# Two graph layers in fp32 on one core: fewer fp32 blocks late, a third pair of split buffers, another lift, landing and opening

### What is the reference?

```python
# layer 0
msg  = x @ W + B
sens = exp(-(1/adj - 1)**2 / 0.5)
x = layernorm(x + where(adj < 1, sens, 0) @ msg)
# layer 1: a hyperbolic layer on the ball of curvature 1
h = proj(mobius_matvec(weight, x));  h = proj(mobius_add(h, proj(expmap0(bias))))
t = adj @ logmap0(h)                       # the second pass over adj
h = proj(expmap0(t));  y = proj(expmap0(relu(logmap0(h))))
out = layernorm(x + y)
```

### Which lines change?

- The late rows from 1 on keep one fp32 block (the fifth) in place of the second, fifth and eighth, and `pair_hi` and `pair_lo` have three buffers, not two. By the tables 110 blocks of the 133 are split, 85 before. The scratch that the program reserves for software DMA is set to 2048, and `NSTAGE` goes from 4 to 3.
- The lift transposes with `eye` in place of multiplying by `center`; mean and variance come from `bn_stats` and `bn_aggr`, and `x1` is written by four `tensor_scalar` (subtract, multiply).
- The landing has its mean and variance by the same statistics. ScalarE's square and two wide operations on VectorE go; four `scalar_tensor_tensor` scale and add in one. It has ten stages, twelve before.
- Opening: the first block's logarithm stands ahead of the bias norm on ScalarE, the second block is loaded before `x_cols`, the fold of the weights moves into row 0 of layer 0, and the first `x_in` load waits for a block.
- Rows of `x` are numbered so that each partition's four rows lie together in DRAM: `x1_dram` and `out` are moved in pieces of 2 KB. `adj` is permuted on the host to match, in blocks of the same form.

```diff
-NSTAGE = 4
+NSTAGE = 3
-NS = 2
+NS = 3
-WHOLE = (1, 4, 7)
+WHOLE = (4,)
-LAND_VECTOR = (3, 9, 10, 12, 14, 15, 16, 17, 18, 20, 22, 23)
-LAND_SCALAR = (8, 11, 13, 19, 21)
+LAND_VECTOR = (4, 9, 10, 12, 14, 16, 16, 17, 20, 21)
+LAND_SCALAR = (9, 12, 13, 19)
-LAND_TENSOR = 4
+LAND_TENSOR = 2
...
-    x1_blocks = x1_dram.rearrange("(n t p) f -> n p t f", t=T, p=P)
-    out_blocks = out.rearrange("(n t p) f -> n p t f", t=T, p=P)
+    out_blocks = out.rearrange("(n p t) f -> n p t f", p=P, t=T)
...
             load(0, 0)
             for dst, src in ((w0_sb, w0), (b0_sb, b0), (b1_sb, b1)):
                 sp.dma_start(dst, src).then_inc(small_loaded, 16)
+            load(0, 1)
             for i in range(4):
...
-                if i < 3:
-                    load(0, i + 1)
+                if i < 2:
+                    load(0, i + 2)
...
+            pool.wait_ge(l0_done, 1)
             pool.dma_start(x_in[:, :, :], x_blocks[0]).then_inc(xin_loaded, 16)
...
             logs(0)
+            bias_norm()
+            inverses(0)
             logs(1)
-            inverses(0)
...
                 if k == 4:
                     dve.wait_ge(o_turned, i + 1)
-                    mark(v.tensor_copy(row[:, :, :], turned[:, :, :]))
+                    for t in range(T):
+                        ins = v.bn_stats(stats[:, t, :], turned[:, t, :])
+                    mark(ins)
                 if k == 5:
                     after_mark()
-                    link(v.tensor_tensor(sq[:, :, :], row[:, :, :], row[:, :, :], ALU.mult))
-                    v.tensor_reduce(q(4), sq[:, :, :], AX, ALU.add).then_inc(var_ready, 1)
+                    for t in range(T):
+                        ins = v.bn_aggr(moments[:, t, :], stats[:, t, :])
+                    ins.then_inc(var_ready, 1)
...
                 if k == 11:
-                    v.tensor_tensor(row[:, :, :], row[:, :, :], wide(3), ALU.mult).then_inc(x1_ready, 1)
+                    for t in range(T):
+                        ins = v.tensor_scalar(row[:, t, :], turned[:, t, :], moments[:, t, 0:1], s[:, 3, t:t + 1],
+                                              ALU.subtract, ALU.mult)
+                    ins.then_inc(x1_ready, 1)
...
                 if stage == 6:
                     after_mark()
-                    link(v.tensor_tensor(x1_t[:, :, :], x1_t[:, :, :], wide(18), ALU.mult))
                     dve.wait_ge(y_xin_loaded, (i + 1) * 16)
                     if i > 0:
                         dve.wait_ge(out_stored, i * 16)
-                    mark(v.tensor_tensor(row[:, :, :], x1_t[:, :, :], x_in[:, :, :], ALU.add))
+                    for t in range(T):
+                        ins = v.scalar_tensor_tensor(row[:, t, :], x1_t[:, t, :], s[:, 18, t:t + 1], x_in[:, t, :],
+                                                     ALU.mult, ALU.add)
+                    ins.then_inc(y_sum_ready, 1)
                 if stage == 7:
-                    after_mark()
-                    link(v.tensor_reduce(q(3), row[:, :, :], AX, ALU.add))
-                    mark(v.tensor_scalar(q(1), q(3), -1.0 / P, None, ALU.mult))
-                if stage == 8:
-                    after_mark()
-                    v.tensor_tensor(row[:, :, :], row[:, :, :], wide(1), ALU.add).then_inc(y_dev_ready, 1)
-                if stage == 9:
-                    dve.wait_ge(dev_sq_ready, i + 1)
-                    v.tensor_reduce(q(0), sq[:, :, :], AX, ALU.add).then_inc(y_var_ready, 1)
-                if stage == 10:
-                    dve.wait_ge(y_rstd_ready, i + 1)
-                    refined_rstd()
-                if stage == 11:
-                    v.tensor_tensor(row[:, :, :], row[:, :, :], wide(3), ALU.mult).then_inc(y_ready, 1)
+                    dve.wait_ge(y_sum_ready, i + 1)
+                    for t in range(T):
+                        ins = v.bn_stats(stats[:, t, :], row[:, t, :])
+                    link(ins)
+                    for t in range(T):
+                        ins = v.bn_aggr(moments[:, t, :], stats[:, t, :])
+                    ins.then_inc(y_var_ready, 1)
...
-                    mm(turned[:, t, :], o_t[:, t, :], center_sb[:, :], start=True, stop=True)
+                    nc.tensor.transpose(turned[:, t, :], o_t[:, t, :], eye_sb[:, :])
...
-        "adj": adj.reshape(NB, BLK, NB, T, P).transpose(0, 2, 4, 3, 1),
+        "x_cols": x.reshape(NB, P, T, P).transpose(3, 0, 2, 1).reshape(P, N),
+        "adj": adj.reshape(NB, P, T, NB, P, T).transpose(0, 3, 4, 5, 2, 1).reshape(NB, NB, P, T, BLK),
...
-    nc = bacc.Bacc("TRN2", target_bir_lowering=False, num_devices=1)
+    nc = bacc.Bacc("TRN2", target_bir_lowering=False, num_devices=1, dynamic_dma_scratch_size=2048)
-    x1_dram = nc.dram_tensor("x1_rows", (N, P), mybir.dt.float32).ap()
+    x1_dram = nc.dram_tensor("x1_rows", (NB, P, T, P), mybir.dt.float32).ap()
```

More of the change, by code:

```diff
@@ L136 @@
 PRE_LINKS = 8
-LIFT_LINKS = 27
+LIFT_LINKS = 26
 def gnn_kernel(nc, x_cols, adj, w0, b0, w1, w1_cols, b1, eye, center, x1_dram, part_dram, out):
@@ L181, in gnn_kernel @@
         s = sb("s", [P, 32, T])
+        stats = sb("stats", [P, T, 6])
+        moments = sb("moments", [P, T, 2])
         with ExitStack() as first:
@@ L260, in gnn_kernel @@
         relu_sq_ready = sem("relu_sq_ready")
-        y_dev_ready = sem("y_dev_ready")
-        dev_sq_ready = sem("dev_sq_ready")
+        y_sum_ready = sem("y_sum_ready")
         y_norms_ready = sem("y_norms_ready")
@@ L362, in store_x1 @@
                 pool.wait_ge(x1_ready, i + 1)
-                pool.dma_start(x1_blocks[i], row[:, :, :]).then_inc(x1_stored, 16)
+                pool.dma_start(x1_dram[i], row[:, :, :]).then_inc(x1_stored, 16)
                 pool.wait_ge(x1_stored, (i + 1) * 16)
@@ L374, in _ @@
                     store_x1(n // NB - 1)
-            pool.dma_start(x_in[:, :, :], x1_blocks[0]).then_inc(y_xin_loaded, 16)
+            pool.dma_start(x_in[:, :, :], x1_dram[0]).then_inc(y_xin_loaded, 16)
             pool.wait_ge(part_stored, len(FLUSHES) * 16)
@@ L387, in _ @@
                 if i + 1 < NB:
-                    pool.wait_ge(y_dev_ready, i + 1)
-                    pool.dma_start(x_in[:, :, :], x1_blocks[i + 1]).then_inc(y_xin_loaded, 16)
+                    pool.wait_ge(y_sum_ready, i + 1)
+                    pool.dma_start(x_in[:, :, :], x1_dram[i + 1]).then_inc(y_xin_loaded, 16)
                 pool.wait_ge(y_ready, i + 1)
@@ L402, in chained @@
                 act.wait_ge(act_step, count)
[L405 to L409, removed]
             def logs(n):
@@ L434, in lift @@
                     act.wait_ge(var_ready, i + 1)
-                    chained(nc.scalar.activation(q(1), q(4), ACT.Ln, scale=1.0 / P, bias=LN_EPS), i * 2 + 3)
+                    chained(nc.scalar.activation(q(1), moments[:, :, 1].unsqueeze(1), ACT.Ln, bias=LN_EPS), i * 2 + 3)
                     nc.scalar.activation(q(2), q(1), ACT.Exp, scale=-0.5).then_inc(rstd_ready, 1)
@@ L462, in lift, with bias_norm @@
                     nc.scalar.activation(q(28), q(27), ACT.Ln, bias=1.0).then_inc(sumart_ready, 1)
+            def bias_norm():
+                act.wait_ge(bias_sq, 1)
+                chained(nc.scalar.activation(c[:, 1:2], c[:, 0:1], ACT.Ln), 1)
+                nc.scalar.activation(c[:, 2:3], c[:, 1:2], ACT.Exp, scale=-0.5)
+                chained(nc.scalar.activation(c[:, 3:4], c[:, 1:2], ACT.Exp, scale=0.5), 2)
+                nc.scalar.activation(c[:, 4:5], c[:, 3:4], ACT.Exp, scale=-2.0).then_inc(bias_exp, 1)
             logs(0)
+            bias_norm()
+            inverses(0)
             logs(1)
-            inverses(0)
             for n in range(NB * NB):
@@ L519, in land @@
                 if stage == 3:
-                    act.wait_ge(y_dev_ready, i + 1)
-                    nc.scalar.activation(sq[:, :, :], row[:, :, :], ACT.Square).then_inc(dev_sq_ready, 1)
-                if stage == 4:
                     act.wait_ge(y_var_ready, i + 1)
-                    chained(nc.scalar.activation(q(1), q(0), ACT.Ln, scale=1.0 / P, bias=LN_EPS),
+                    chained(nc.scalar.activation(q(1), moments[:, :, 1].unsqueeze(1), ACT.Ln, bias=LN_EPS),
                             i * 2 + 4 + 2 * NB)
@@ L559, in links, with bias_square @@
                 assert state["count"] == count, state["count"]
-            def pre():
+            def bias_square():
                 dve.wait_ge(small_loaded, 48)
@@ L565, in pre, with bias_vector @@
                 v.tensor_scalar(c[:, 0:1], c[:, 5:6], MIN_NORM2, None, ALU.max).then_inc(bias_sq, 1)
+            def bias_vector():
                 dve.wait_ge(bias_exp, 1)
@@ L579, in pre, with fold @@
                 link(v.tensor_tensor(c[:, 3:4], c[:, 5:6], c[:, 6:7], ALU.mult))
[L580 to L587, removed]
+            def fold(b):
+                if b == 3:
+                    dve.wait_ge(hb_turned, 1)
+                    v.tensor_copy(hb_col[:, :], turned[:, 0, 0:1]).then_inc(hbcol_ready, 1)
```

(58 more changed lines are left out.)

### Where does the old version spend its time?

The page is one execution under the profiler, slowest core; times in us unless marked ns, Lnnn a source line. Parts: engine busy times, 40 slices in busy tenths (PEclk is TensorE's granted clock), DMA queues, the critical chain, the costliest instruction groups (busy, mean ns, idle before and its releaser), DMA issues.

```text
span 1894.3 us, 14371 instructions
## 1 busy us (share of the span) xinstructions
PE 1791.2 (95%) x4889; PEld 891.1 (47%) x4889; DVE 1677.5 (89%) x1887; ACT 1645.3 (87%) x1375; POOL 80.4 (4%) x120
## 2 busy tenths in 40 slices
PE   5877989999999999999999999999999999999995
PEld 3432434344444444444444444444444566666663
DVE  6999999999999999999999899989997778887786
ACT  7999999999999999999999999999995555555553
POOL 0000000000000000000000000000000000000000
PEclk9999999999999999999999999999999999999997
DMA  7556768686878786768576766675656999999992
GB/s 304 199 177 239 287 262 298 264 291 235 308 252 308 259 318 217 279 233 297 193 273 217 288 238 246 198 260 200 249 195 245 348 376 365 357 356 376 361 381 85
DMA packets 77737, 513.11 MB, mean 271 GB/s; under 512 B 9312, under 2 KB 10208, under 8 KB 18912
## 3 DMA queue, kind: packets, MB, share of 16 engines
q1 hardware_dynamic: 67104, 481.78, 68.5%
q0 software_dynamic: 10560, 30.42, 5.6%
HBM read 494.34 MB, written 17.83 MB: 270 GB/s over the span
## 4 chain that ended last, share of the span: by engine, by line
PE 37%; ACT 37%; DVE 17%; issue 6%; DMA 3%; SPq 0%; POOL 0%; ACTq 0%; DVEq 0%
PE acc L868 13%; ACT wt L416 12%; ACT wt L422 11%; ACT wt L428 11%; PE acc L960 7%; PE acc L895 6%; DVE wt L598 5%; DVE wt L604 4%; DVE pair_lo L762 3%; PE acc L950 3%; DMA pair<-in_adj 3%; PE acc L952 3%; PE acc L951 3%; PE acc L908 2%; ACT pair_hi L487 2%
## 5 line engine op out<-in xcount | busy, mean ns | idle before, releaser
L868 PE MATMUL acc<-wt,msg 128*128 128x512 f32 x2048 | 927.4, 602 | 62.8 <-DVE wt L604 62.4
L598 DVE SCALAR_TENSOR_TENSOR wt<-pair,wt 128x2048 f32<-128x2048 f32 x256 | 585.9, 2289 | 88.4 <-ACT wt L422 87.8
L868 PEld LDWEIGHTS acc<-wt,msg 128*128 128x128 f32 x2048 | 388.1, 192 | 570.9 <-issue 479.2
L604 DVE SCALAR_TENSOR_TENSOR wt<-pair,wt 128x2048 f32<-128x2048 f32 x256 | 584.5, 2284 | 0.0
L416 ACT ACTIVATE wt<-pair 128x2048 f32<-128x2048 f32 x256 | 485.3, 1896 | 11.8 <-DMA pair<-in_adj 7.6
L428 ACT ACTIVATE wt<-wt 128x2048 f32<-128x2048 f32 x256 | 485.1, 1895 | 1.7 <-DVE wt L598 1.7
L422 ACT ACTIVATE wt<-wt 128x2048 f32<-128x2048 f32 x256 | 484.9, 1894 | 0.0
L762 DVE TENSOR_TENSOR pair_lo<-pair,pair_hi 128x1024 fp32r<-128x1024 f32 x170 | 205.7, 1219 | 74.8 <-ACT pair_hi L487 73.6
L908 PE MATMUL acc<-other,tan 128*128 128x512 f32 x528 | 237.4, 592 | 0.0
L895 PE MATMUL acc<-pair,tan 128*128 128x512 f32 x456 | 205.0, 592 | 0.0
L487 ACT ACTIVATE pair_hi<-pair 128x1024 fp32r<-128x1024 f32 x170 | 170.2, 1047 | 10.9 <-PE acc L952 10.1
(11 more groups left out here) (147 smaller groups left out, 717.2 us busy)
## 6 DMA issues: line engine op xcount, KB each, us to landing
pair<-in_adj SPq DMA_DIRECT2D x389, 1024.0 KB, 5.2
other<-in_adj SPq DMA_DIRECT2D x66, 1024.0 KB, 6.9
early_sums<-part POOLq DMA_DIRECT2D x36, 256.0 KB, 4.2
x_in<-in_x_cols POOLq DMA_DIRECT2D x16, 256.0 KB, 4.1
tan<-in_x_cols SPq DMA_DIRECT2D x4, 1024.0 KB, 11.7
x_rows<-row POOLq DMA_DIRECT2D x16, 256.0 KB, 6.0
x_in<-x_rows POOLq DMA_DIRECT2D x16, 256.0 KB, 6.6
part<-early_sums POOLq DMA_DIRECT2D x16, 256.0 KB, 8.2
```

The source lines that it names most:

```text
L598: v.scalar_tensor_tensor(buf, pair[n % NA][:, :, :], 0.5, buf, ALU.subtract, ALU.mult).then_inc(z_ready, 1)
L604: v.scalar_tensor_tensor(buf, pair[n % NA][:, :, :], 1.0, buf, ALU.is_lt, ALU.mult).then_inc(w_ready, 1)
L868: last = mm(acc0[odd][:, :], msg[:, b, t, :], wt[(i * NB + b) % NX][:, t, :], start=(b == 0 and t == 0), stop=(b == NB - 1 and t == T - 1))
```

### What were the times without the change?

| | |
|---|---|
| median of 3 runs | 1892.94 us (1892.48 to 1893.04) |
| profiled execution: its time, its span | 1896.14 us, 1894.3 us |
| TensorE matmul busy | 1791.2 us (95%) |
| VectorE busy | 1677.5 us (89%) |
| ScalarE busy | 1645.3 us (87%) |
| DMA, mean | 271 GB/s, 513.11 MB |
| granted clock, mean | 0.989 |
| 60 to 1440 us (layer 0) | ScalarE busy 1363 of 1380 us, DMA share about 0.7 |
| 1500 to 1850 us (late stage) | TensorE busy 347 of 350 us, VectorE 280, ScalarE 196 |

### Did it help?

New time over old: 0.9781, so faster.

| | before | after |
|---|---|---|
| median of 4 runs | 1892.99 us (1892.48 to 1893.71) | 1851.61 us (1851.06 to 1851.97) |
| ratio, 95% interval | | 0.9781 [0.9764, 0.9798] |
| profiled execution: time, span | 1896.14 us, 1894.3 us | 1851.06 us, 1849.2 us |
| first late block starts on TensorE | 1451.89 us | 1440.14 us |
| from there to TensorE's last late product | 418.2 us | 392.5 us |

The change is 41 us faster. Of the 45.1 us between the two profiled spans, 11.8 lie in layer 0, 25.7 in the late stage and 7.6 behind the last late block; the profiled execution before was 3 us longer than its median, so some of these are up to 3 us too large.

What follows compares the result with a forecast made beforehand. With TensorE busy nearly all the late stage, VectorE and DMA were taken to limit its gain: 9 + 2.5 (opening) + 2.5 (last landing) + 1 (lift) = 15 us, so 1878 us, 8 times in 10 between 1863 and 1888.

Steps and rivals of the forecast that it cites:

- the late stage allows 5 to 14 us: Late stage, layer 1: VectorE and DMA were said to allow a gain between 5 and 14 us; 9 was taken.
- The DMA term: Late stage: about 140 MB between 1470 and 1855 us; at 380 GB/s, the best rate seen, 369 us against 385.
- VectorE as the other limit: Late stage: two more subtractions per converted block, 60 us in all, on an engine busy 80 of 100 us.
- the new landing saves VectorE little: Landing: it trades wide operations for groups of four small ones, so VectorE was expected to gain little; no size given.
- TensorE's price of a block: Late stage: a split block was said to take 2.7 us on TensorE, an fp32 block about 3.45 us.
- The small terms: Outside the late stage's 9 us: opening 2.5 us, last landing 2.5 us, lift by transposes 1 us.
- The opening: Start of the kernel: the new load order brings the third logarithm some 3 us earlier; counted as 2.5 us.
- The lift: Lift by transposes: it touches a stage that ScalarE bounds, so it was put at 1 us.
- ScalarE bounds layer 0: Lift's stage: ScalarE was taken to set its time, so the lift by transposes was given only 1 us.
- The end: Last landing: fewer wide steps behind each other and larger stores were to give 2.5 us.
- The way to the other side: Late stage: VectorE becomes the bound and its in-order waits outweigh TensorE's gain, about 1902 us; slower was given 0.06.
- a term of 18 us: Late stage: 25 blocks changed from fp32 to split, at 0.72 us each, take 18 us of work from TensorE.

### Why was the prediction wrong, and where it was right?

**The main cause.** The change took 41.4 us (1892.99 to 1851.61), most of it in the late stage, where TensorE no longer waits for the split's low parts and where the conversion of blocks from fp32 to split products, which costs 29 us alone, pays. In the two profiled executions, whose spans differ by 45.1 us, the late stage is 25.7 us shorter (418.2 to 392.5), layer 0 11.8 and the end 7.6. The 25.7 us have two halves. With the three fp32 blocks a late row put back and all else changed, the kernel took 1862.87 us and its late stage 405.1 us: 13.1 us come without any conversion, and the conversion adds 12.6.

The first half is time that TensorE stood. Its work in the late stage (48 fp32 blocks, 85 split ones, the transposes) adds up to 403 us. Before, the stage took 418.2 us, and between 1500 and 1800 us TensorE's weight loads and matmuls waited for the low parts, which VectorE makes from ScalarE's high parts:

```profile
PEld acc L950 <- DVE pair_lo L762: 11.5, 30, 1.2
...
PE acc L950 <- DVE pair_lo L762: 2.2, 5, 0.8
```

In the whole stage these were 12.7 and 2.2 us. In the changed kernel with the three fp32 blocks put back they are gone. Which of the new slots, the new operations and the third pair of buffers took them away was not run without the conversion.

The second half, the conversion, pays only where ScalarE can run far enough ahead of VectorE. With the conversion alone in the kernel before, it took 1922.17 us, 29 us slower than before. In the changed kernel three parts carry it, and without any one of them the late stage is longer than the 405.1 us without conversion. With its own operations, but in the old slots of the landing (a slot is half a block), the kernel took 1890.61 us (39 us more; late stage 427.8). With the old wide operations in the new slots it took 1877.28 us (25.7 us more; late stage 415.7); that kernel also had one more square on VectorE. With two pairs of buffers it took 1873.29 us (21.7 us more; late stage 413.5). These don't add up to the gain, since each needs the others.

**How the slots do it.** ScalarE and VectorE work through their instructions in order, splits and landing steps mixed. Where ScalarE's step needs a result that VectorE makes one slot earlier, ScalarE can be no further ahead than that slot once a row, however many buffers there are. In the old slots the variance came at slot 20 and its logarithm at 21; in the new ones at 17 and 19, and the norms' logarithm and the transposes also got more room. With the old slots ScalarE stood 47.0 us in 300 for the moments and VectorE then 32.8 us for the high parts; after the change these are 15.9 and 1.7 us. With the old landing in the old slots, removing one such hand-over (ScalarE's square of the deviations) gave nothing (1912.40 and 1912.87 us, the second with 11 us more work on VectorE): the wait moved to the next one, 48.7 us to 65.2. ScalarE's wait alone is not the cost: with the old operations in the new slots it still stood 45.1 us in 300 for the variance, but VectorE only 2.1 us for high parts, and VectorE was busy for 291.7 of 300 us. The cost comes where VectorE has used up what ScalarE had ready.

**The step that failed: the late stage allows 5 to 14 us.** The prediction let the conversion take 18 us of work from a TensorE that is busy nearly all the time, and cut that to 9, for VectorE and DMA. The stage gave 25.7 us, more than the 18. Two things were wrong. First, TensorE's waits were put at nothing: the modelled busy time (297.3 of 300 us) reads as a stage full of work, but the work adds up to 403 of 418.2 us, and the 13.1 us above come from there. Second, the range itself: the prediction's own rows give 385 - 369 = 16 us by DMA and 385 - (0.8 x 385 + 60) = 17 us by VectorE, and 5 to 14 is worked out from neither.

The DMA term took the best late stretch before, 380 GB/s, for a limit. It was none: in the trace before the same engines moved 422 and 423 GB/s from 10 to 20 and from 20 to 30 us, and after the change two late stretches of 100 us moved 403 GB/s, with 0.6 us in 300 in which ScalarE waited for a load. The busy share of the DMA engines (0.98) misled: in the kernel with the conversion alone it was 0.93 at 339 GB/s. The Trainium skill, "DMA: Bandwidth & Descriptors", section "Specifications", gives about 358 GB/s as HBM's limit for one core, and its section "Bandwidth" 425 GB/s for one large transfer with the pair's other core idle; this trace's 403 GB/s lies above the first, and the measurement decides. Whether the 2 KB pieces helped DMA was not tried.

**VectorE as the other limit** was named rightly but not added up. From the rows of the kernel before it would have been 220 subtractions of 1.20 us and 16 landings of 6.9 us (162.5 us for 135 of the ones and 76.3 us for 11 of the others, in 300 us): 375 us, against 386 from the first split block on, so 11 us at most. In the trace after the change the subtractions take 1.17 us each, more of them directly behind one another, and the landing 6.2 us, so about 356 us. The prediction's "the new landing saves VectorE little" is off by that 0.7 us a row, 11 us in all. The four groups of small operations take 1.14, 0.87, 0.38 and 1.12 us where six wide ones of about 0.69 stood. The Trainium skill, "VectorE: DVE Perf Modes", section on the TRN2 errata, says that each instruction pays a fixed cost, so that many small tiles are dearer than one large; the trace agrees in direction (four `tensor_scalar` of 128x128 in 1.12 us, one `tensor_tensor` of 128x512 in 0.69), but here fewer passes outweigh it.

**TensorE's price of a block was right**, 2.72 us split and about 3.43 in fp32. It paid 11.3 us and not 18, for with the fp32 blocks put back TensorE is the bound (300 of 300 us busy), and with them converted VectorE is (290.8 of 300).

**The small terms.** The opening was put at 2.5 us; the first lift's logarithm on ScalarE comes at 126.44 us, not 127.62, so about 1.2 (with the new opening and the old lift it came at 127.21), as the fifth block's load kept the rest. The lift was put at 1 us; with the old lift the changed kernel took 1856.63 us, so 5.0, and the first late block came 6.6 us later. The step that failed there is that ScalarE bounds layer 0, so nothing else counts: ScalarE does, but stood for DMA loads, for TensorE and for VectorE's lift in small pieces, 4.0, 3.7 and 5.0 us in all, and these shrank to 1.5, 1.2 and 2.6. Some 4 of the 11.8 us in layer 0 weren't isolated, and the start of the late stage differed by up to 6 us between kernels with the same layer 0 (1439.35 to 1445.19 us). The end was put at 2.5 us and gave 7.6: the landing's chain was 3.4 us shorter, and 3.7 us came from its start, 1.1 us behind TensorE's end and not 4.8, since VectorE is done with the landing of the row ahead; the prediction didn't look at that.

**The way to the other side** that the prediction named (VectorE in order eats more than TensorE gives, 1902 us) is near what the conversion alone does, 1922.17 us, but there VectorE is busy for 260.6 of 300 us and not full: the engines wait for each other. The mistake was to take the slots, the buffers and the new landing for mere helpers of a term of 18 us.

### What carries over to other kernels?

Where two engines run in order and hand results to each other, look for the hand-over with the least distance in both programs: it caps how far one can run ahead, whatever buffers there are, and taking it away only uncovers the next short one. Widen all of them, then count each engine's work in the stage; the change is worth the step from the old bound to the next engine's sum. A rate or a busy share of the DMA engines seen in a stage that something else bounds is no limit: look whether the engine that sets the stage waits for a load (with three fp32 blocks put back ScalarE waited 46.0 us in 300 for loads, but TensorE, which set the stage, for nothing). And a TensorE that is modelled as busy may still be waiting: add up its products and compare.

### What did the runs show of the hardware that was not expected?

The DMA engines' busy share hardly tells their room: 0.92 went with 338 GB/s (old landing, square on VectorE), 0.97 with 364 (before), and 0.99 both with 381 (three fp32 blocks put back) and with 395 (after), in the same 300 us.

With the new opening TensorE's granted clock is lower for a while: from 20 to 45 us it was 0.80 to 0.86 of 2.4 GHz on average in the eight kernels with it, and 1.00 in the two with the old one. In the profile after it was 0.50, which is 1.2 GHz, from 20 to 24 us. In the new opening TensorE runs 24 small matmuls from 11.79 us for 5.08 us and then stands for 6.51 us; with the old one it ran 16 of them and stood for 3.65 and 4.54 us. Nothing seems to hang on it: ScalarE is busy for 23.5 of these 25 us.
